# Scheduling of squares, totals, statistics and the last load in a fused GroupNorm and dynamic-convolution kernel

## The edit

ScalarE now squares the second part of half t+2 and the first part of half t+3 in step t, where it squared both parts of half t+3; at step 60 the one left over is made up. Image 1's statistics, and those of all later images, stand behind the projection: TensorE's sum_stats goes between project and conv_c's second group, VectorE's take_stats behind the wait for that group. In step 1 the gates of image 1 come behind conv_c's last group, in a PSUM place of their own. At the start ScalarE takes both totals of half 1, and GpSimd adds the two pairs of half 3 into one, so that VectorE totals 1152 columns there instead of 2304. In the last steps GpSimd folds the weights ahead of the sums, and the last load (half 63) is issued right behind that of half 62, ahead of the store of half 56. VectorE's strips of step 1 stand one place later.

```diff
--- before.py
+++ after.py
@@ -117,6 +117,7 @@
         c_ps = ctx.enter_context(nc.psum_tensor("c_ps", [P, 4, BANK], f32))
 
         gate_ps = c_ps[:, 3, 400:400 + TAPS + 1]
+        first_gate_ps = ab_ps[:, 3, 400:400 + TAPS + 1]
         stat_ps = c_ps[:, 3, 416:424]
         ref_ps = c_ps[:, 3, 440:440 + N]
         zb_ps = c_ps[:, 3, 432:433]
@@ -197,6 +198,10 @@
                     eng.wait_ge(x_loaded_low[h % SLOTS], 16 if h < SLOTS else 32)
 
 
+        def gate_of(n):
+            return first_gate_ps if n == 1 else gate_ps
+
+
         def stats_of(m):
             return stats[:, 2 if m == 0 else m % 2, :]
 
@@ -261,12 +266,15 @@
             with nc.allow_non_contiguous_dma(reason="the first pixel of each image"):
                 sp.dma_start(pixels[:], x_d.rearrange("n p w -> p n w")[:, :, 0]).then_inc(pixels_loaded, 16)
 
+
             for h in range(STEPS - GROUPED):
                 store(h)
                 if h == 0:
                     load(SLOTS)
-                elif 1 < h and h - 1 + SLOTS < STEPS:
+                elif 1 < h and h - 1 + SLOTS < STEPS - 1:
                     load(h - 1 + SLOTS)
+                if h == STEPS - 1 - SLOTS:
+                    load(STEPS - 1)
             for h in range(STEPS - GROUPED, STEPS):
                 for g in range(GROUPS):
                     store_group(h, g)
@@ -283,15 +291,19 @@
                 here(pool, h, 2 * CROWS * j, 2 * CROWS * (j + 1))
                 if h == 2 and j == 0:
                     pool.wait_ge(first_by_dve, 1)
-                if h == 3 and j == 0:
-                    pool.wait_ge(first_by_act, 1)
-                if h == 3 and j == 1:
-                    pool.wait_ge(first_by_dve, 2)
+                if h == 3:
+                    pool.wait_ge(first_by_act, 1 + j)
                 nc.gpsimd.tensor_tensor(sums[h % 2][:, j * SUMPIX:(j + 1) * SUMPIX], quarter(h, 2 * j),
                                         quarter(h, 2 * j + 1), ALU.add).then_inc(summed, 1)
 
+
+            def fold_pair():
+                pool.wait_ge(summed, 2 * EARLY)
+                nc.gpsimd.tensor_tensor(sums[1][:, 0:SUMPIX], sums[1][:, 0:SUMPIX], sums[1][:, SUMPIX:2 * SUMPIX],
+                                        ALU.add).then_inc(summed, 1)
+
             def sums_before(h):
-                return 2 * min(h, EARLY) + 3 * max(h - EARLY, 0)
+                return 2 * EARLY + 1 + 3 * (h - EARLY)
 
             def sum_quarter(h, j):
                 if j == 1:
@@ -343,12 +355,16 @@
             for h in range(HALVES, EARLY):
                 pair(h, 0)
                 pair(h, 1)
+            fold_pair()
             for t in range(1, STEPS):
                 n, k = t // HALVES, t % HALVES
                 ahead = t + AHEAD < STEPS
+                last = t + AHEAD >= STEPS - 2
+                if last and k == 1 and n + 1 < N:
+                    fold_weights(n + 1)
                 if ahead:
                     sum_quarter(t + AHEAD, 1)
-                if k == 1 and n + 1 < N:
+                if not last and k == 1:
                     fold_weights(n + 1)
                 if ahead:
                     sum_quarter(t + AHEAD, 2)
@@ -371,14 +387,16 @@
                                      bias=ref[:, m:m + 1], scale=-1.0,
                                      accum_out=stats_of(m)[:, 4 + p:5 + p]).then_inc(squared, 1)
 
-            def first_total():
-                act.wait_ge(summed, 3)
-                part = sums[1][:, 0:SUMPIX]
-                nc.scalar.activation(part, part, ACT.Copy, accum_out=stats_of(0)[:, 1:2]).then_inc(first_by_act, 1)
+
+            def first_total(j):
+                act.wait_ge(summed, 3 + j)
+                part = sums[1][:, j * SUMPIX:(j + 1) * SUMPIX]
+                nc.scalar.activation(part, part, ACT.Copy, accum_out=stats_of(0)[:, 1 + j:2 + j]
+                                     ).then_inc(first_by_act, 1)
 
             def total(h):
                 wait(act, totalled, h - HALVES)
-                act.wait_ge(summed, 2 * EARLY + 3 * (h + 1 - EARLY))
+                act.wait_ge(summed, 2 * EARLY + 1 + 3 * (h + 1 - EARLY))
                 part = sums[h % 2][:, 0:SUMPIX]
                 nc.scalar.activation(part, part, ACT.Copy,
                                      accum_out=stats_of(h // HALVES)[:, h % HALVES:h % HALVES + 1]
@@ -413,7 +431,8 @@
             for h in range(HALVES):
                 square(h, 0)
                 square(h, 1)
-            first_total()
+            first_total(0)
+            first_total(1)
             square(2, 0)
             square(2, 1)
             act.wait_ge(f_zeroed, 1)
@@ -427,6 +446,8 @@
                 if end:
                     if ahead:
                         total(t + AHEAD - 1)
+                    if t == STEPS - AHEAD - 1:
+                        square(t + AHEAD - 1, 1)
                     take_st(t)
                     if t + AHEAD < STEPS:
                         square(t + AHEAD, 0)
@@ -434,13 +455,12 @@
                     if t + AHEAD < STEPS:
                         square(t + AHEAD, 1)
                     continue
-                if t + AHEAD < STEPS:
-                    square(t + AHEAD, 0)
+                if t != 1:
+                    square(*((AHEAD, 0) if t == 0 else (t + AHEAD - 1, 1)))
                 take_st(t)
                 if ahead and t % HALVES == 0:
                     total(t + AHEAD - 1)
-                if t + AHEAD < STEPS:
-                    square(t + AHEAD, 1)
+                square(*((AHEAD, 1) if t == 0 else (t + AHEAD, 0)))
                 take_fields(t)
 
         @block.vector
@@ -454,15 +474,14 @@
                 dve.wait_ge(zb_ready, 1)
 
 
-            def first_total(k):
-                part = sums[0][:] if k == 0 else sums[1][:, SUMPIX:2 * SUMPIX]
-                dve.wait_ge(summed, 2 if k == 0 else 4)
-                nc.vector.tensor_reduce(stats_of(0)[:, 2 * k:2 * k + 1], part, AX.X, ALU.add
-                                        ).then_inc(first_by_dve, 1)
+            def first_total():
+                dve.wait_ge(summed, 2)
+                nc.vector.tensor_reduce(stats_of(0)[:, 0:1], sums[0][:], AX.X, ALU.add).then_inc(first_by_dve, 1)
 
             def second_total(k):
-                dve.wait_ge(summed, 2 * (HALVES + k + 1))
-                nc.vector.tensor_reduce(stats_of(1)[:, k:k + 1], sums[k][:], AX.X, ALU.add).then_inc(totalled, 1)
+                dve.wait_ge(summed, 6 if k == 0 else 2 * EARLY + 1)
+                part = sums[0][:] if k == 0 else sums[1][:, 0:SUMPIX]
+                nc.vector.tensor_reduce(stats_of(1)[:, k:k + 1], part, AX.X, ALU.add).then_inc(totalled, 1)
 
             def strip_maximum(h, j):
                 m, p = h // HALVES, 3 * (h % HALVES) + j
@@ -492,10 +511,10 @@
 
             def take_gates(n):
                 dve.wait_ge(gates_summed, n + 1)
-                nc.vector.scalar_tensor_tensor(fbias[:], gate_ps[:, TAPS:TAPS + 1], -1.0, b1, ALU.mult,
+                nc.vector.scalar_tensor_tensor(fbias[:], gate_of(n)[:, TAPS:TAPS + 1], -1.0, b1, ALU.mult,
                                                ALU.add).then_inc(fbias_ready, 1)
                 dve.wait_ge(fbias_ready, n + 1)
-                g = gate_ps[0:CM, 0:TAPS].rearrange("p (q k) -> p q k", q=1).to_broadcast([CM, CHUNKS, TAPS])
+                g = gate_of(n)[0:CM, 0:TAPS].rearrange("p (q k) -> p q k", q=1).to_broadcast([CM, CHUNKS, TAPS])
                 at = tapsel[:, :].rearrange("p (q k) -> p q k", q=CHUNKS)[:, :, 0:TAPS]
                 nc.vector.tensor_scalar(at, g, fbias[0:CM, :], 0.0, ALU.add, ALU.max
                                         ).then_inc(tapsel_ready, 1)
@@ -511,24 +530,35 @@
                 part = group(h, g)
                 nc.vector.scalar_tensor_tensor(part, c_banks(h, g)[:, :, 0:GPIX], zbias[:], part, ALU.add,
                                                ALU.add).then_inc(c_added, 1)
+
+
+
+            def strips_due(t, g):
+                late = 1 if t == 1 else 0
+                return max(3 * EARLY, min(3 * (t + AHEAD) + g - late, 3 * STEPS))
+
+            def strips(t, g):
+                before = strips_due(t, g - 1) if g > 1 else strips_due(t - 1, 3)
+                for s in range(before, strips_due(t, g)):
+                    strip_maximum(s // 3, s % 3)
+                    if s % STRIPS == STRIPS - 1:
+                        pool_maxima(s // STRIPS)
 
             take_ref(0)
             for h in range(HALVES):
                 for j in range(3):
                     strip_maximum(h, j)
             pool_maxima(0)
-            first_total(0)
-            first_total(1)
+            first_total()
             take_zbias()
+            take_ref(1)
             take_stats(0)
-            take_ref(1)
             strip_maximum(2, 0)
             take_gates(0)
             strip_maximum(2, 1)
             strip_maximum(2, 2)
             for t in range(STEPS + 1):
                 n, k = t // HALVES, t % HALVES
```

(54 more changed lines are left out.)

## The program it belongs to

```python
# x: (32, 128, 96, 96) f32; Cm = 32
def _gn(v, G=32, eps=1e-5):            # mean and variance of each image's groups of 4 channels
    g = v.reshape(B_, G, C_ // G, H_, W_)
    m = jnp.mean(g, axis=(2, 3, 4), keepdims=True)
    s = jnp.var(g, axis=(2, 3, 4), keepdims=True)
    return ((g - m) / jnp.sqrt(s + eps)).reshape(v.shape)

def conv(x, w1, b1, wk, bk, b_adap, w_fuse, b_fuse):
    f = relu(conv1x1(x, w1, b1))                                         # 128 -> 32 channels
    pooled = x.reshape(N, C, 3, H // 3, 3, W // 3).max(axis=(3, 5))      # 3x3 of each channel
    g = relu(conv1x1(pooled, w1, b1))
    W_dyn = wk * g[:, :, None] + bk            # each image's own 3x3 kernels
    y = grouped_conv3x3(f, W_dyn, padding=1) + b_adap
    return conv1x1(y, w_fuse, b_fuse)                                    # 32 -> 128 channels

out = x + conv(_gn(x), ...)
```

## Where the time went without the edit

| | before |
|---|---|
| time, median of 3 runs | 744.78 us (743.81 to 745.48) |
| the profiled execution's own time | 742.58 us |
| its span in the profile | 740.8 us |
| VectorE (DVE) busy | 687.9 us (93%) |
| TensorE (PE) busy | 628.8 us (85%) |
| ScalarE (ACT) busy | 571.2 us (77%) |
| GpSimd (POOL) busy | 572.5 us (77%) |
| DMA | 303.53 MB, mean 410 GB/s |

### Profiler output for the unedited kernel

How to read it: one execution, slowest core, us unless ns; L and a number is a source line. 1 busy time by engine, 2 the same in 40 slices (tenths; PEclk the granted TensorE clock), 3 DMA queues, 4 the chain that set the end, 5 groups by cost and what they waited for, 6 DMA issues and landing times.

```text
span 740.8 us, 14308 instructions
## 1 busy us (share of the span) xinstructions
PE 628.8 (85%) x5738; PEld 257.2 (35%) x5738; DVE 687.9 (93%) x555; ACT 571.2 (77%) x708; POOL 572.5 (77%) x420
## 2 busy tenths in 40 slices
PE   1889989999998889888888888889888888889794
PEld 0333333333333333333333333333333333333341
DVE  6899999999999999989999999999999999999965
ACT  6778898888878877778878788778788777789730
POOL 6779888889788889787789777788777797797710
PEclk9999999999999999999999999999999999999998
DMA  9998999999999999999999999999999999999878
GB/s 359 423 358 324 398 414 432 427 430 429 426 432 430 429 429 428 431 428 431 429 431 427 426 424 428 424 427 421 431 422 423 427 417 394 425 425 417 345 274 293
DMA packets 31058, 303.53 MB, mean 410 GB/s; under 512 B 6736, under 2 KB 13200, under 8 KB 14096
## 3 DMA queue, kind: packets, MB, share of 16 engines
q1 hardware_dynamic: 30848, 302.48, 97.8%
q10 hardware_dynamic: 144, 0.13, 0.1%
HBM read 151.60 MB, written 150.99 MB: 408 GB/s over the span
## 4 chain that ended last, share of the span: by engine, by line
DMA 36%; DVE 35%; POOL 11%; PE 8%; issue 8%; ACT 1%; SPq 0%; DVEq 0%; POOLq 0%; ACTq 0%
DVE x_sb L512 19%; DMA x_out<-x_sb 18%; DMA x_sb<-x_in 17%; DVE strip_max L473 13%; POOL sums L304 10%; PE c_ps L625 3%; PE ab_ps L612 1%; PE ab_ps L601 1%; PE ab_ps L584 1%; DVE stats L465 1%; PE c_ps L645 1%; DVE tapw L505 1%; DVE stats L460 1%; DVE tapsel L500 0%; PE ab_ps L592 0%
## 5 line engine op out<-in xcount | busy, mean ns | idle before, releaser
L512 DVE SCALAR_TENSOR_TENSOR x_sb<-c_ps,zbias,x_sb 128x1536 f32<-128x1536 f32 x190 | 342.1, 1801 | 6.7 <-PE c_ps L625 6.7
L473 DVE TENSOR_REDUCE strip_max<-x_sb 128x3 f32<-128x1536 f32 x192 | 332.5, 1735 | 0.2 <-DMA x_sb<-x_in 0.2
L304 POOL TENSOR_TENSOR sums<-sums,x_sb 128x1152 f32<-128x1152 f32 x120 | 317.5, 2646 | 12.9
L370 ACT ACTIVATE squares<-x_sb,ref 128x2304 bf16<-128x2304 f32 x128 | 282.8, 2209 | 37.8 <-DMA x_sb<-x_in 33.4
L304 POOL TENSOR_TENSOR sums<-x_sb 128x1152 f32<-128x1152 f32 x60 | 159.8, 2663 | 78.3 <-DMA x_sb<-x_in 75.2
L625 PE MATMUL c_ps<-fields,tapw 32*128 32x384 f32 x1520 | 181.3, 531 | 12.9 <-DVE x_sb L512 12.2
L584 PE MATMUL ab_ps<-x_sb,w_fold 128*32 128x480 f32 (+2 forms) x1536 | 157.6, 536 | 25.1 <-ACT fields L409 24.4
L392 ACT ACTIVATE f_sb<-ab_ps,fbias 128x480 f32<-128x480 f32 (+1 forms) x192 | 115.8, 632 | 57.4 <-PE ab_ps L584 54.2
L612 PE MATMUL ab_ps<-s_sb,const_sb 32*128 32x384 f32 x1152 | 137.9, 488 | 9.9 <-ACT s_sb L399 9.9
L601 PE MATMUL ab_ps<-f_sb,stw 128*32 128x392 f32 x1152 | 139.4, 497 | 6.6 <-ACT f_sb L392 6.6
L612 PEld LDWEIGHTS ab_ps<-s_sb,const_sb 32*128 32x128 f32 x1152 | 71.6, 184 | 69.1 <-ACT s_sb L399 32.9
(11 more groups left out here) (50 smaller groups left out, 230.8 us busy)
## 6 DMA issues: line engine op xcount, KB each, us to landing
x_out<-x_sb SPq DMA_DIRECT2D x60, 2304.0 KB, 19.0
x_sb<-x_in SPq DMA_DIRECT2D x52, 2304.0 KB, 16.7
x_sb<-x_in SPq DMA_DIRECT2D x20, 1152.0 KB, 16.9
x_out<-x_sb SPq DMA_DIRECT2D x12, 768.0 KB, 4.9
x_sb<-x_in SPq DMA_DIRECT2D x6, 768.0 KB, 8.4
const_sb<-const_in SPq DMA_DIRECT2D x1, 352.5 KB, 10.5
const_sb<-const_in ACTq DMA_DIRECT2D x1, 128.0 KB, 5.1
w_sb<-w_in SPq DMA_DIRECT2D x1, 64.0 KB, 10.6
```

What stands on the lines that cost most here:

```text
L304: nc.gpsimd.tensor_tensor(to, quarter(h, 0) if j == 1 else to, quarter(h, j), ALU.add).then_inc(summed, 1)
L370: nc.scalar.activation(squares[:], half(h)[:, j * QPIX:(j + 1) * QPIX], ACT.Square, bias=ref[:, m:m + 1], scale=-1.0, accum_out=stats_of(m ...
L473: nc.vector.tensor_reduce(strip_max[:, p, :], blocks, AX.XY, ALU.max).then_inc(maxed, 1)
L512: nc.vector.scalar_tensor_tensor(part, c_banks(h, g)[:, :, 0:GPIX], zbias[:], part, ALU.add, ALU.add).then_inc(c_added, 1)
```

## Expected

The prediction took full DMA engines, with VectorE 95 to 99% busy, to bound the middle. From 744.8 us it took 2.2 at the start and 0.8 at the end: 741.8 us, range 738.5 to 745.5.

## Timing with the edit

Run time went up by 6.0%.

The changed kernel takes 788.82 us (median of 6 runs, 786.67 to 791.08) against 744.99 us before: a ratio of 1.060, 95% interval 1.0585 to 1.0622. That is 44 us slower, far outside the forecast range.

A forecast was written before the change was run, and what follows sets the result against it.

The forecast's parts named there:

- a change there only moves waits about: Between about 60 and 680 us: DMA engines full, VectorE 95 to 99% busy, so only the two ends can win time.
- The start: 2.2 us won: Start: image 1's gates later and less VectorE totalling send the first store 3 to 4 us earlier; 2.2 of 2.8 us won.
- The end: 0.8 us won: End: statistics behind the projection hide most of TensorE's 2.31 us wait; after an extra square and later folds, 0.8 us won.
- The forecast's own counter-case: Tail: image 30's mean 3.4 us later, sums queue, extra square holds take_st; 4 us lost, 746.6 us; slower 0.18.
- The slower side: Whole kernel slower, chance 0.18; its strongest case was a tail paying 4 us and eating the start's gain, 746.6 us.

## Looking back

### Why the prediction was wrong

**The main cause.** In the changed kernel the statistics of images 2 to 31 (TensorE's sum_stats and VectorE's take_stats, which give the mean) stand behind the projection instead of ahead of it. The mean therefore comes 3.8 us later after the last sum of its image, and the engines wait for one another in a ring around it. With squares and statistics of images 2 to 31 put back, and all the rest of the change kept, the kernel took 743.8 us; with the squares alone put back 785.4; as changed 788.8. So the place of the statistics costs about 42 us (785.4 - 743.8), the later squares beside it some 3, and everything else together nothing that can be measured. The two places belong together, though: with the statistics alone put back, and the squares left late, TensorE waited for the late square and the kernel took 850.9 us.

**How it costs.** Before, the total of an image went straight into the statistics, ahead of the product and the projection, and the mean came 2.9 us after GpSimd's last sum (453.8 to 456.7 us in the trace of before), about the length of one more sum of 2.65 us, which GpSimd had to do anyway. Now ScalarE's take_f (it writes conv_a's result as f) and the projection stand between, and it comes 6.7 us after (248.8 to 255.5). Two rings close over it:
- through GpSimd, ScalarE, TensorE and VectorE: six sums of 2.65 us, the fold of 2.85 and some 4.2 us of waiting for the mean, 23.2 us an image at full clock;
- through TensorE and VectorE: mean, fold, gates, conv_c, conv_a, conv_c, additions and strips, mean. TensorE stands 1.5 to 1.7 us before the gates, and in 18 of the 28 images between 60 and 760 us conv_a then ran longer than at full clock; where the granted clock fell to 0.50 it took 3.8 us for 2.3, and it is 23.5 us an image.

Before, an image took 22.0 us on the mean. The changed kernel's are mostly 23.1 to 23.6 us, 23.47 on the mean, and 29 images make 41.7 of the 47.8 us between the two profiled spans. With two unread products filling TensorE's stand the clock came back to 0.990 and the kernel still took 782.7 us; with the fold one sum later on GpSimd it took 786.5; with both 763.5. Opening either ring alone leaves the other. The Trainium skill, in TensorE: Matmul & The Clock Gate, section What's actually happening, says that the throttled state is the default and activity releases it: the trace agrees, since in most images the clock fell behind a stand and 0.947 became 0.990 once the stand was filled.

With both rings open 20 us are still lost. In those traces the turn is 22.54 us, 16 us more over 29 images than before, and the end is as slow as in the changed kernel. What is seen in each image is a wait of 1.3 us of VectorE for the gates: between mean and gates it has one addition and one strip to do, where it had two of each before. No run took this wait away while the statistics stood late.

**The step that failed: "a change there only moves waits about".** The forecast said that between 60 and 680 us the DMA engines are full and VectorE 95 to 99% busy, and so priced the whole middle at zero; it cost 41.7 us. A full DMA and a busy VectorE showed that little could be won there, not that nothing could be lost. The loop that makes an image's gates was not far behind: VectorE already waited 19.5 us for the mean, 23 times, and GpSimd's sums were 10% of the chain. What the step lacked was a sum around that loop with the pieces in their new order: five sums of 2.65 us, the total 1.3, take_f 1.7, the projection 2.2, the statistics, conv_c and the mean 1.5, and the fold 2.85 are 22.8 us, above the 22.0 us that an image took. In the old order, without take_f and the projection, the same sum is 18.9 us. The DMA share hardly fell, from 1.01 to 0.99, while its rate fell from 426 to 404 GB/s. The Trainium skill's Perfetto Trace Analysis, section Optimization Strategy, advises to look for the gaps on the engine that should be saturated and for what will end them; this trace agrees, as VectorE's waits grew by about 48 us and the span by 47.8. The same section of the Trainium skill offers too few buffers as a reason for gaps that repeat; here it was the order of the program.

**The start: 2.2 us won.** The forecast took the first store's leaving for the moment its bytes move. The first half of the step held: VectorE's wait for the gates of image 1 went, and the store was issued at 47.90 us instead of 50.72. But issuing it now took 3.93 us instead of 0.83, the DMA moved 3 GB/s from 50 to 52 us (16 before), and the first load that waits for this store was issued at 59.05 us against 59.06: nothing was won. With the loop's squares and statistics put back the store was issued at 47.18 and that load at 58.69, 0.4 us earlier; the lead of the gates was 0.4 us at 598 us too, and the kernel's time did not differ from before's (ratio 0.9991, 0.9971 to 1.0011). In all these traces the transfer of the images' first pixels, issued at some 23 us on the same queue ahead of the store, lands only at about 53 us. That the store's bytes wait behind it fits these rows and was not tried.

**The end: 0.8 us won.** It was a loss. The forecast's own counter-case said that the mean of image 30 comes half a step later, the last six sums queue behind it on GpSimd, and some 4 us are lost. From the gates of image 30 to those of image 31 it was 22.24 us before and 27.72 in the changed kernel, 5.5 us more. It was 24.2 us with squares and statistics where they stood and 27.1 with the squares alone put back: so by these traces, one of each, 2.9 us come from the late statistics, 0.6 from the late squares and 1.9 from the rest, the moved folds and the last load among it. The forecast saw the late mean in the last image only, though it is in every one.

**The range.** The slower side was priced by that tail alone (746.6 us). It was a loss of one image; the same lateness, repeated by 30 images, was not asked about.

### What to carry to other kernels

When a small piece of a repeated loop is put later, add up the loop that passes through it once around, engine by engine, and compare it with the time of a turn: a full DMA or a busy engine bounds the gain of a change, never its loss. When undoing one suspected wait hardly moves the time, open the next longest loop as well before the theory is given up: here two edits brought 2 and 6 us alone and 25 together. A lag found in the last turn should be multiplied by the number of turns before it is called small. And an earlier issue of a transfer is a gain only if the transfer also lands earlier: look at the next one that waits for it.

### What the runs showed of the hardware

TensorE's clock fell with its busy share nearly unchanged: 85% before and 84% after, at 0.997 and 0.947. That share counts the instructions at the length that the lower clock gives them; the 628.8 us of work of before would be 80% of the longer span. What the changed trace has more of is a stand before the gates, 1.5 to 1.7 us in 30 images (49.1 us in all). Two products of together 1.88 us in it brought 0.990, though the stand of up to 1.5 us before the projection then came 31 times (37.3 us in all) instead of 12 times (15.1 us). The same stand before the gates did not always end in a low clock: from 232 to 265 us it was there twice (1.57 and 1.52 us) with the clock at 1.00 throughout. Of conv_a's second part (21 instructions) behind it, 28 could be read between 60 and 760 us: 10 took the 2.28 us of full clock and 18 took 2.84 to 3.98 us. With the two products in the stand, all 29 that could be read took 2.28 us. Which stands the clock answers to, or whether it is the sum of the work, stays open here.
